# Gate and up projections as seven block products for a pair of 512-token chunks, with the activations kept in DRAM, on one Trainium2 core

## The edit

Two chunks are now worked on together as a pair. For a tile of F, the 2 x 2 blocks (gate and up rows by the two halves of H) times the 2 x 2 blocks of the data (halves of H by the two chunks) are computed in Winograd's form of Strassen's algorithm: seven products of 4 triples each instead of eight. It needs four sums of weight blocks per tile of F (S1 to S4, on VectorE, each then split into high and low part), four sums of data blocks per pair (T1 to T4), copies of partial sums out of PSUM by ScalarE, and sums of them with other PSUM banks on VectorE. Gate and up weights are read once for two chunks. Activations, already split, are written to DRAM and read back during the down projection of each chunk, which now takes one tile of F at a time and accumulates all eight output tiles in the eight banks of PSUM. The down adapter's first product is computed as the activations appear. Weight buffers become a ring of six half slabs, converted five ahead, behind a ring of four raw slabs. All loops are unrolled in the program.

```diff
+SUPERS = CHUNKS // 2
+HK = KT // 2
...
+A11, A12, S2, S1, S3, S4, A22 = range(7)
+NS = 6
+LEAD = NS - 1
...
+B11, B12, B21, B22, T1, T4, T2 = range(7)
+T3 = B12
...
+DOWN_ORDER = ((0, 1, FT - 1) + tuple(range(2, FT - 1)) + (FT,), tuple(range(FT + 1)))
...
+    act_d = nc.dram_tensor("act_d", (CHUNKS, FT + 1, P, 2, TOK), fp32).ap()
...
+            def act_load(s, t, q):
+                c, f = 2 * s + t, DOWN_ORDER[t][q]
+                tile = act_tile(c, q)
+                if t == 0 and q < 4:
+                    if q == 2:
+                        return
+                    sp.wait_ge(pdn_done, s * ENTRIES + (ENTRIES if q == 3 else ENTRIES - 1))
+                    sp.wait_ge(act_stored[tile], 16 * (FT // 2 * (s + 1) + (s + 1 if tile < 2 else 0)))
+                elif t == 1 and q < 4:
+                    sp.wait_ge(slab_used, s * OPS + O_D[0] + 2 * (FT + 1 - 4 + q) + 2)
+                else:
+                    sp.wait_ge(slab_used, s * OPS + O_D[t] + 2 * (q - 4) + 2)
...
+                if f == FT:
+                    sp.dma_start(stage[:, tile, 0].bitcast(fp32), act_d[c, f, :, 0]).then_inc(act_full[tile], 16)
+                else:
+                    sp.dma_start(stage[:, tile].bitcast(fp32), act_d[c, f]).then_inc(act_full[tile], 16)
...
+                for i in range(2, FT):
+                    gate_up(s, i)
+                    if i % 2 == 1:
+                        b_group(s, (i + 1) // 2, which[s])
...
+            def store_act(s, i, t):
+                tile = (2 * i + t) % 4
+                pool.wait_ge(act_ready, 2 * (FT * s + i) + t + 1)
+                pool.dma_start(act_d[2 * s + t, i], stage[:, tile].bitcast(fp32)).then_inc(act_stored[tile], 16)
...
+                    ae.wait_ge(slab_used, at0 + O_GU + 7 * i + 1)
...
+                    rnd(X[i % 2], ps_a[i % 2][:]).then_inc(copied, 1)
...
+                    ae.wait_ge(slab_used, at0 + O_GU + 7 * i + 3)
+                    rnd(Y[i % 2], ps_a[i % 2][:]).then_inc(copied, 1)
+                    hi(op + 3)
...
+                    ae.wait_ge(summed, 3 * n + 1)
+                    ae.activation(X[i % 2], X[i % 2], ACT.Silu).then_inc(silu_done, 1)
+                    hi(op + 4)
...
+                    rnd(Z, ps_a[i % 2][:]).then_inc(copied, 1)
+                    hi(op + 5)
...
+            def calc_s1(s, i):
+                u = s * UNITS + up_unit(i)
+                ve.wait_ge(raw_full[u % RAW], unit_full(u))
+                if s + i > 0:
+                    before = s * OPS + O_GU + 7 * i - 7 if i else (s - 1) * OPS + O_GU + 7 * (FT - 1)
+                    ve.wait_ge(slab_ready, before + S4 + 1)
+                ve.tensor_tensor(s_tmp[:, 0], up_raw(s, i, 0), up_raw(s, i, 1), ALU.add).then_inc(s_ready, 1)
+
+            def calc_s2(s, i):
+                u = s * UNITS + gate_unit(i)
+                ve.wait_ge(raw_full[u % RAW], unit_full(u))
+                ve.wait_ge(s_ready, s_count(s, i, S1))
+                ve.tensor_tensor(s_tmp[:, 1], s_tmp[:, 0], gate_raw(s, i, 0), ALU.subtract).then_inc(s_ready, 1)
+
+            def calc_s3(s, i):
+                ve.tensor_tensor(s_tmp[:, 2], gate_raw(s, i, 0), up_raw(s, i, 0), ALU.subtract).then_inc(s_ready, 1)
+
+            def calc_s4(s, i):
+                ve.wait_ge(slab_ready, s * OPS + O_GU + 7 * i + S1 + 1)
+                ve.tensor_tensor(s_tmp[:, 0], gate_raw(s, i, 1), s_tmp[:, 1], ALU.subtract).then_inc(s_ready, 1)
...
+            def x_sums_first(kk):
+                b11, b12, b21, b22 = (xst[:, xbuf("plain", kk, b)] for b in PLAIN)
+                x_t1(0, kk)
+                ve.wait_ge(t_calc[T1], kk + 1)
+                ve.tensor_tensor(b22, b22, b12, ALU.subtract).then_inc(t_calc[T2], 1)
+                x_low(0, T1, kk, xbuf("plain", kk, B12))
+                ve.wait_ge(t_calc[T2], kk + 1)
+                ve.tensor_tensor(b21, b21, b22, ALU.subtract).then_inc(t_calc[T4], 1)
+                x_low(0, T2, kk, xbuf("plain", kk, B22))
+                x_low(0, T4, kk, xbuf("plain", kk, B21))
...
+            def gate_tail(s, i):
+                n = FT * s + i
+                a, e = ps_a[i % 2][:], ps_e[:]
+                x, y = X[i % 2], Y[i % 2]
+                ve.wait_ge(up_done, n + 1)
+                ve.wait_ge(silu_done, 2 * n + 1)
+                ve.tensor_tensor(x, x, a, ALU.mult).then_inc(gated, 1)
+                ve.wait_ge(copied, 3 * n + 3)
+                ve.tensor_tensor(Z, Z, e, ALU.add).then_inc(gated, 1)
+                ve.wait_ge(silu_done, 2 * n + 2)
+                ve.wait_ge(gated, 3 * n + 2)
+                ve.tensor_tensor(y, y, Z, ALU.mult).then_inc(gated, 1)
+
+            def act_low(s, i, t):
+                n = FT * s + i
+                ve.wait_ge(act_hi, 2 * n + t + 1)
+                tile = (2 * i + t) % 4
+                low_part(stage[:, tile, 1], Y[i % 2] if t else X[i % 2], stage[:, tile, 0]).then_inc(act_ready, 1)
...
+                    lo(op + 2)
+                    if i == 0:
+                        r_low(s, 1)
+                    if not last_pair:
+                        calc_s1(s, i + 1)
+
+                    ve.wait_ge(copied, 3 * n + 1)
+                    ve.wait_ge(g1_done, n + 1)
+                    ve.tensor_tensor(x, x, ps_d[:], ALU.add).then_inc(summed, 1)
+                    if not last_pair:
+                        calc_s2(s, i + 1)
+                    lo(op + 3)
+
+                    ve.wait_ge(copied, 3 * n + 2)
+                    ve.wait_ge(slab_used, at0 + O_GU + 7 * i + 4)
+                    ve.tensor_tensor(y, y, ps_e[:], ALU.add).then_inc(summed, 1)
+                    lo(op + 4)
...
+                    ve.wait_ge(g2_done, n + 1)
+                    ve.wait_ge(summed, 3 * n + 2)
+                    ve.tensor_tensor(y, y, ps_c[:], ALU.add).then_inc(summed, 1)
+                    lo(op + 6)
+                    if not last_pair:
+                        calc_s4(s, i + 1)
...
+            def product(s, i, j, ps, g, start, counts=None):
+                n = s * OPS + O_GU + 7 * i + j
+                ready(n)
+                for kk in range(HK):
+                    if i == 0 and counts is not None:
+                        pe.wait_ge(counts, HK * s + kk + 1)
+                    last = three(ps[:], op_tile(n, 0, kk), op_tile(n, 1, kk), xr[:, g, 0, kk], xr[:, g, 1, kk], start and kk == 0)
+                last.then_inc(slab_used, 1)
+
+            def lora(s, e, t, which, ps):
+                first = t * TOK + (e % 2) * 256 + which * P
+                return mm(ps[:], b_st[:, first:first + P], r_mv[:, 2 * t + which], stop=True)
...
+            def p_down(s, f):
+                for t in range(2):
                     for half in range(2):
...
+                        last = mm(ps_pd[t][0:64, :], adn[:, f, t], stage[:, (2 * f + t) % 4, half], stop=half == 1)
+                last.then_inc(pdn_done, 1)
...
-                with pe.Fori(0, GROUPS - 1) as g:
-                    for k in range(GROUP):
-                        gu_tile(g, k, False)
-                for k in range(GROUP):
-                    gu_tile(0, k, True)
...
+                for i in range(FT):
+                    n = FT * s + i
+                    a = ps_a[i % 2]
+                    if i == 1:
+                        pe.wait_ge(rem_gated, 2 * s + 2)
+                    product(s, i, 0, a, B11, True)
+                    if i == 0:
+                        pe.wait_ge(const_hi, 1)
+                        if s > 0:
+                            pe.wait_ge(out_evac, 2 * s * KT)
+                        t_lora(0)
+                    if i > 0:
+                        pe.wait_ge(summed, 3 * n - 2)
+                    product(s, i, 1, ps_d, B21, True)
+                    if i == 0:
+                        t_lora(1)
+                    pe.wait_ge(copied, 3 * n + 1)
+                    product(s, i, 2, a, T2, False, t_ready[T2])
+                    if i == 0:
+                        pe.wait_ge(r_ready, 3 * s + 1)
+                    pe.wait_ge(b_ready, B_STEPS * s + i + 2)
+                    lora(s, i + 1, 0, 0, ps_d).then_inc(g1_done, 1)
+                    if i == 0:
+                        pe.wait_ge(r_ready, 3 * s + 2)
+                    else:
+                        pe.wait_ge(gated, 3 * n - 1)
+                    product(s, i, 3, ps_e, T1, True, t_ready[T1])
+                    if i == 0:
+                        for t in range(2):
+                            for which in range(2):
+                                last = lora(s, 0, t, which, ps_rem[t])
+                        last.then_inc(rem_done, 1)
+                    else:
+                        if i == 1:
+                            pe.wait_ge(rem_ready, 2 * s + 2)
+                            pe.wait_ge(adn_ready, 2 * s + 2)
+                            for t in range(2):
+                                last = mm(ps_pd[t][0:64, :], adn[:, FT, t], phl[:, t], start=True)
```

(209 more changed lines are left out.)

1252 lines of the change are left out of this document (777 added, 475 removed).

## The program it belongs to

```python
def lora_add(base, inp, A, B):
    Ab = A[layer_idx][lora_indices]
    Bb = B[layer_idx][lora_indices]
    t = jnp.einsum('bri,bni->bnr', Ab, inp)
    return base + jnp.einsum('bor,bnr->bno', Bb, t) * SCALE
gate = lora_add(jnp.einsum('bnh,fh->bnf', x, W_gate), x, A_gate, B_gate)
up = lora_add(jnp.einsum('bnh,fh->bnf', x, W_up), x, A_up, B_up)
act = jax.nn.silu(gate) * up
down = lora_add(jnp.einsum('bnf,hf->bnh', act, W_down), act, A_down, B_down)
...
gate_logits = jnp.einsum('bsd,ed->bse', x, gate_w)
weights, selected = jax.lax.top_k(gate_logits, K)
weights = jax.nn.softmax(weights.astype(jnp.float32), axis=2).astype(x.dtype)
result = jnp.einsum('bsd,od->bso', x, base_w) + base_b
w_full = jnp.sum(jax.nn.one_hot(selected, E, dtype=x.dtype) * weights[..., None], axis=2)
low = jnp.einsum('bsd,erd->ebsr', x, lora_A)
lora_out = jnp.einsum('ebsr,eor,bse->bso', low, lora_B, w_full)
result = result + SCALING * lora_out
```

## The kernel as it stood

| quantity | value |
|---|---|
| device time, median of 3 runs | 1778.79 us (1775.59 to 1779.63) |
| span of the profiled execution | 1785.2 us, 22138 instructions |
| TensorE (PE) busy | 99% of the span, 7748 matmuls |
| VectorE (DVE) busy | 37% |
| ScalarE (ACT) busy | 34% |
| GpSimd (POOL) busy | 2% |
| data moved by DMA | 207.13 MB, mean 116 GB/s |

### Profiler output for the unedited kernel

How to read it: one execution, slowest core, us unless ns; L and a number is a source line. 1 busy time by engine, 2 the same in 40 slices (tenths; PEclk the granted TensorE clock), 3 DMA queues, 4 the chain that set the end, 5 groups by cost and what they waited for, 6 DMA issues and landing times.

```text
span 1785.2 us, 22138 instructions
## 1 busy us (share of the span) xinstructions
PE 1764.3 (99%) x7748; PEld 1439.1 (81%) x7748; DVE 655.2 (37%) x881; ACT 598.8 (34%) x800; POOL 32.9 (2%) x64
## 2 busy tenths in 40 slices
PE   8999999999999999999999999999999999999998
PEld 6888878878788887887878888788778888878877
DVE  5333333334333333333343333333334333333333
ACT  5343323232344332322234333232313433323221
POOL 0000000001000000000100000000010000000001
PEclk9999999999999999999999999999999999999999
DMA  6333333334433332333443333233344333324333
GB/s 201 112 103 100 107 98 112 123 118 134 138 107 102 103 112 91 118 121 114 156 130 103 103 104 110 81 124 123 119 144 138 97 100 111 103 79 142 121 115 124
DMA packets 64523, 207.13 MB, mean 116 GB/s; under 512 B 8162, under 2 KB 11234, under 8 KB 64482
## 3 DMA queue, kind: packets, MB, share of 16 engines
q1 hardware_dynamic: 59106, 189.74, 33.0%
q0 software_dynamic: 4800, 15.73, 2.6%
q10 hardware_dynamic: 576, 1.05, 0.2%
HBM read 198.10 MB, written 8.39 MB: 116 GB/s over the span
## 4 chain that ended last, share of the span: by engine, by line
PE 98%; DMA 1%; issue 0%; DVE 0%; ACT 0%; DVEq 0%; SPq 0%
PE bank L646 30%; PE bank L647 30%; PE bank L648 30%; PE bank L701 2%; PE bank L721 2%; PE bank L766 1%; PE bank L672 1%; DMA raw<-in_w_stream 1%; PE bank L746 0%; PE bank L747 0%; PE bank L751 0%; PE bank L790 0%; ACT slab L320 0%; DVE slab L452 0%; PE bank L797 0%
## 5 line engine op out<-in xcount | busy, mean ns | idle before, releaser
L320 ACT ACTIVATE slab<-raw 128x1024 fp32r<-128x1024 f32 (+2 forms) x324 | 331.6, 1026 | 944.0 <-PE bank L648 921.9
L452 DVE TENSOR_TENSOR slab<-raw,slab 128x1024 fp32r<-128x1024 f32 (+2 forms) x324 | 382.7, 1183 | 663.3 <-ACT slab L320 653.9
L646 PE MATMUL bank<-xs,slab 128*128 128x512 f32 x1376 | 538.6, 391 | 14.5 <-DVE xs L452 7.6
L647 PE MATMUL bank<-xs,slab 128*128 128x512 f32 x1376 | 537.9, 391 | 0.0
L648 PE MATMUL bank<-xs,slab 128*128 128x512 f32 x1376 | 537.8, 391 | 0.0
L646 PEld LDWEIGHTS bank<-xs,slab 128*128 128x128 f32 x1376 | 259.8, 189 | 69.5 <-issue 8.1
L648 PEld LDWEIGHTS bank<-xs,slab 128*128 128x128 f32 x1376 | 259.9, 189 | 54.2
L647 PEld LDWEIGHTS bank<-xs,slab 128*128 128x128 f32 x1376 | 260.0, 189 | 54.0
L646 PE MATMUL bank<-act,slab 128*128 128x512 f32 x672 | 261.9, 390 | 0.0
L647 PE MATMUL bank<-act,slab 128*128 128x512 f32 x672 | 261.5, 389 | 0.0
L648 PE MATMUL bank<-act,slab 128*128 128x512 f32 x672 | 261.4, 389 | 0.0
(11 more groups left out here) (104 smaller groups left out, 856.2 us busy)
## 6 DMA issues: line engine op xcount, KB each, us to landing
raw<-in_w_stream SPq DMA_DIRECT2D x306, 512.0 KB, 3.3
b_raw<-in_b_gu SPq DMA_DIRECT2D x56, 192.0 KB, 3.8
x_stage<-in_x_t SPq DMA_DIRECT2D x36, 256.0 KB, 3.4
res<-in_x_t POOLq DMA_DIRECT2D x32, 256.0 KB, 3.2
out<-res POOLq DMA_DIRECT2D x28, 256.0 KB, 2.9
b_raw<-in_b_dn SPq DMA_DIRECT2D x8, 256.0 KB, 4.9
b_raw<-in_lora_b SPq DMA_DIRECT2D x8, 256.0 KB, 4.6
raw<-in_a_dn SPq DMA_DIRECT2D x8, 176.0 KB, 2.3
```

The lines of the kernel that those rows point to most:

```text
L320: return ae.activation(dst, src, ACT.Copy)
L452: return ve.tensor_tensor(dst, src, high.bitcast(fp32), ALU.subtract)
L646: pe.matmul(ps, w_hi, m_hi, start=start, stop=False)
L647: pe.matmul(ps, w_hi, m_lo, start=False, stop=False)
```

## Timing with the edit

New time over old: 0.9671, so faster.

The changed kernel takes 1721.64 us (median of 4 runs, 1719.98 to 1722.83), the kernel before 1779.21 us in the same comparison. The ratio is 0.9671, with a 95% interval of 0.9648 to 0.9694. It is faster by 57.6 us; 101 us were forecast.

The account below looks back on a forecast made before the run. TensorE was taken to bound the kernel, busy for 1764.3 of 1785.2 us. The forecast was 1778.8 - 115 (matmuls removed) + 14 (start and joins) = 1678 us, range 1662 to 1704, chance of faster 0.95.

Parts of the forecast that it names:

- The saving on TensorE: Gate and up: one of 8 triples goes, 504 matmuls at 228 ns, taking 115 us off TensorE.
- The steady state: Tiles of F: VectorE's added work, near 14 us, hides behind TensorE's 20.9 us; down is fed at 190 GB/s.
- The strongest way to be slower: Tiles of F: VectorE makes TensorE wait over 2.8 us in each of 42, about 1796 us; chance of slower 0.04.
- The term for the start and the joins: Start and joins between stages: 14 us added to the time.
- the 12 us of the start: Start: 4 MB of data must be split and summed on VectorE before the third product, costing 12 us.
- the 2 us of the joins: Joins between stages: 2 us added.
- The range: Whole kernel: 1662 to 1704 us around the predicted 1678 us.

## Review

### Why the forecast of the gain was too large

**The saving on TensorE was right.** It was forecast that one block product in eight takes 504 matmuls, or 115 us, off TensorE. The profile counts 7748 before and 7244 after, 504 fewer, at an unchanged rate: 442 recorded matmuls in 100 us of gate and up in both kernels.

**The steady state was right.** It was forecast that the added work fits behind TensorE: about 20 VectorE instructions of 0.69 us in the 20.9 us of a tile, and 190 GB/s in down. Measured: VectorE busy for 60.76 of 100 us with 96 instructions, which is 20 a tile, TensorE without a gap, and 216 GB/s in down without a wait. The strongest way to be slower, a wait of 2.8 us in each of 42 tiles, did not happen.

**The term for the start and the joins failed.** It was put at 14 us, 12 for the start and 2 for the joins. The medians leave 1721.6 - (1779.2 - 115) = 57 us for it, and the profiled executions 1721.0 - (1785.2 - 115) = 51 us. By the rate of matmuls (0.226 us each) the first 100 us lost 42 us where the kernel before lost 11, so the 12 us of the start measured 31. Everything behind the first 100 us lost 40 us, 32 of them in the 140 us around the seam between the two pairs, where the kernel before lost 21, so the 2 us of the joins measured 19. This is the main cause of the missing gain: the data blocks of a pair (16 loads of 256 KB, their splits, their sums) are prepared on a chain that stops TensorE. With the sums, their splits and the loads for them left out the kernel took 1681.7 us instead of 1721.6, 40 us less, about half of it at the start and half at the seam. That is what the sums cost as they are arranged here. How much of it a better arrangement could give back is not shown; the two below gave back 29 us.

- *The seam: the order within one DMA queue.* SyncE issued the base weights in one program with the next pair's data blocks, and those waited for TensorE to reach the stage and then for free staging buffers. With nothing changed but that ScalarE issues the 24 loads of these blocks, the kernel took 1702.2 us instead of 1721.6, and the loss at the seam fell from 32 to 9 us. Bandwidth was not the limit: the faster run moved 183 GB/s there, the slower 165. The list of TensorE's waits had named other things for the base stage, the router's weights on VectorE (5.9 us) and a split (4.3 us). They came late because ScalarE and VectorE stood still behind a slab that had not landed: ScalarE waited 26.2 us for weight loads in those 60 us, and not at all in the variant. The move to ScalarE both frees SyncE's queue from the waits and gives the data blocks a queue of their own; which of the two counts more was not tried apart.
- *The start: eight staging buffers.* The forecast named the load, the splits and the sums of 4 MB, but gave 12 us without adding them up, and overlooked that loads for the third of four rounds wait until the sums of the first are done. With sixteen buffers the kernel took 1711.8 us, 9.8 less, and VectorE's busy time from 20 to 40 us rose from 11.70 to 19.25 us. With this and the loads on ScalarE's queue together it took 1692.9 us; 33 us were then lost at the start and 11 at the seam, each about as with its own repair alone, so the two losses are separate.
- *The start: VectorE's work.* The first pair's 16 splits, 12 sums and 12 splits of sums are 40 VectorE instructions of 0.69 us, 28 us, and TensorE's two block products ahead of them last 2.7 us each. With both repairs and the twelve subtractions for these sums narrowed to 8 columns the kernel took 1687.8 us, 5.2 less for some 7 us of VectorE's time; the rest was ScalarE's halves of the splits, which the subtractions had covered. Moving one small step ahead in their programs, the one that the longest wait named (13.6 us), gave 1720.3 us, within the interval of the changed kernel: 14.3 us of waits on that step and the next became 13.2 us on four names, while VectorE ran from 38 to 60 us without a gap over 0.2 us. With both repairs the start still loses 33 us against 11 in the kernel before; beyond the subtractions this was not taken apart.
- *The clock.* From 20 to 60 us the granted clock is 0.69 and 0.67 (two stretches of 20 us), the mean of time at 1.2 and at 2.4 GHz, around waits of 4.6, 5.0 and 13.6 us without a matmul. In the first 100 us TensorE is busy for 68.5 us for 57.9 us of work, a surplus of 10.6 us; in the kernel before, where it waited 7.6 us once, it is busy for 91.9 us for 89.1, a surplus of 2.8. So some 8 of the 31 us more are matmuls at the lower clock. The Trainium skill, page "TensorE: Matmul & The Clock Gate", section "Part 1: The HAM clock gate", states that throttled is the default state and activity releases it. The traces agree: in the kernel before the first matmuls, after 7.6 us without one, start 0.43 us apart (at 9.04, 9.47 and 9.90 us) and later ones 0.23 us apart (at 16.29, 16.51 and 16.74 us), though the row of that window reads a clock of 1.00. In the run without data sums the clock of the first 100 us rose to 0.97 from 0.85 with the same number of matmuls in the kernel. The clock is thus a surcharge on the waits and no cause of its own.

**The range.** A term of 14 us made of sizes that no row of the old kernel shows was given some 26 us of room upward. It turned out about four times as large (51 to 57 us), and the step had no working: neither the 28 us of VectorE's work nor the waits ahead of each load were added up.

### What to carry to other kernels

When a change makes the work unit larger (here two chunks for one), the steady state can be read from rates, but the fill and the seams have to be walked through: for each load there, write down which wait stands ahead of it in its queue and which buffer it needs, and see what of the current stage lies behind it. Never put loads that wait for a far event ahead of loads that the running stage needs in one in-order queue; another engine's queue cost 0.45 us of that engine for each issue and gave 19.5 us here. And a long wait that names a small step is not yet a cause: look at what the engine of that step did before it. Here VectorE had run without a gap, and moving the step only renamed the wait.

### What the runs showed of the hardware

- DMA on two hardware queues at once was not slower than on one: 183 GB/s over 140 us with both SyncE and ScalarE issuing, 165 with SyncE alone.
- The first 20 us moved 295 GB/s once no load of a data block had to wait for a buffer, against 250 in the kernel before, which had less to load, and 211 after the change. A figure for the rate at which a start can be fed, taken from a start that itself waits or needs less, can be too low.
- Matmuls with a DMA share of 0.63 and 216 GB/s beside them ran at the same rate as with 0.33: 487 in 110 us, 442 in 100.
